# Constant products on TensorE between the steps of a graph kernel's walk

## The chip, the core and the metric

One core of one Trainium2 chip runs the whole kernel. The metric is the device time of one execution in microseconds. Engines are named as the profile does: PE is TensorE (PEld its weight loads), DVE is VectorE, ACT is ScalarE, POOL is GpSimd, SP is SyncE.

## What is computed

A layer over 6250 nodes of width 256 with 100,000 edges: a mean over neighbours with a dense layer, linear attention with four memory slots, and a top-2 mixture of eight experts.

```python
xn = _layernorm(x, axis=-1)
x = x + _L0_gnn_ref(xn, edge_index, W, b) + _L0_mix_ref(xn[None], ...)[0]
x = x + _L0_ffn_ref(_layernorm(x, axis=-1)[None], Wr, br, ln_g, ln_b, W1, b1, W2, b2)[0]
...
# gnn: neigh_mean = segment_sum(x[src], dst) / max(deg, 1); relu(concat([x, neigh_mean]) @ W + b), normed
# mix: q, k, v = rmsnorm(x) @ w_qkv; softmax(k) over nodes, softmax(q) over channels;
#      context = k v^T with memory slots; out = rmsnorm(context q @ w_out + b_out) + x
# ffn: two of eight experts for each node by a softmax router; layernorm, W1, gelu, W2, weighted sum
```

## The kernel before

The program is written by hand for each engine, with semaphores between them; each engine runs its instructions in the order in which they are written. A stretch ahead of the walk normalizes the nodes, makes z (the nodes times the neighbours' half of W) and builds the edge tables. Behind the walk come the routing (nine units of up to six tiles of 128 nodes) and the experts (56 tiles of 256 tokens).

**The walk** sums z over each node's neighbours. It has 832 steps of 128 edges in 104 unrolled blocks of eight; the blocks are numbered here from 0. For each step POOL gathers 128 rows of z by an indirect DMA into `G_half[half]` (L647), where the half alternates with the block; DVE builds the 0/1 matrices S for four steps at a time (L1177); PE multiplies S by the gathered rows into one of four banks (L1612; in fp32, two instructions a product); DVE adds the bank to the accumulator of its tile of nodes (L1193). The waits that tie them:

- POOL, once in four steps (L644): `until(pool, s["p_ready"], step - 2 * STEP_BLOCK + S_GROUP)`, that is, PE is through with the four steps of two blocks before that lie in the place to be overwritten.
- PE, once in four steps: the four gathers have landed and S is built. At each step: DVE has added step - 4, which had the same bank.

**Other work hangs on the steps as hooks**, on PE and on DVE, in the order of the step after which it stands. Blocks 0 to 47 make k and v of one tile each (`kv`, behind step 6, L1620). At block 48 PE, DVE and ACT exchange some small results for the softmax over the nodes. Blocks 48 to 53 add the context (`ctx_mm`, behind step 7). Blocks 54 to 102 mix the output of one tile each: `qu` ahead of step 0 (q and a dense product, L1654), on DVE the softmax of q, `turn_q` behind step 5 (a transpose, L1659), `mix_out` behind step 7 (L1664). Their tile of x comes by SP's queue (`xTs`, one buffer), in line with stores, loads of the experts' weights, and in blocks 63 to 95 parts of W2, which DVE splits (L403, L404). Blocks 70 to 77 also fold the layer norm's offset into the experts' bias: `bfold` behind step 3 and behind step 6 on PE (L1669, into bank 5), fetched by DVE behind steps 4 and 7 (L1292). After block 77 PE waits for the last fetch and transposes the result (L1688).

Bank 7 takes M2 once and the mixed output of each tile; bank 6 takes transposes in its first 128 columns.

Of the kernel before, what the change touches and what calls it, by code (L numbers as in the profile page):

```python
# [10 lines left out]
ALU = mybir.AluOpType  # L11
# [4 lines left out]
P = 128  # L16
N = 6250
D = 256
# [49 lines left out]
def until(eng, sem, value):  # L68

    if isinstance(value, int) and value <= 0:  # L70
        return
    eng.wait_ge(sem, value)
# [22 lines left out]
def blocks(body, first, end):  # L95

    for i in range(first, end):
        body(i, i % 2, i // 2)


def build_program(nc, x, src, dst, gnn_W, gnn_b, w_qkv, mem_kv, w_out, b_out, g_out, g_pre,
                  Wr, br, ln_g, ln_b, W1, b1, W2, b2, out):
    ctx = ExitStack()
    with ctx:  # L104
        def sb(name, shape, dt=F32):
            return ctx.enter_context(nc.sbuf_tensor(name, shape, dt))
# [7 lines left out]
        def sem(name):  # L114
            return ctx.enter_context(nc.semaphore(name))
# [23 lines left out]
        def lend(stage, n):  # L139

            at = taken[stage]
            taken[stage] += n
            if stage != "a":
                assert at + n <= EXPERTS * HC * D - LATE
                return w2s[:, LATE + at:LATE + at + n]
            if at + n <= LATE:
                return w2s[:, at:at + n]
            at = max(at, LATE)
            taken[stage] = at + n
            at += NT * KVW - LATE  # L150
            assert at + n <= EXPERTS * DC * HIDDEN
            return w1s[:, at:at + n]
# [58 lines left out]
        before = sb("before", [P, P], BF16)  # L211
        ones_b = sb("ones_b", [P, P], BF16)
# [18 lines left out]
        qT_s = lend("b", HID)  # L231
        o_s = lend("b", D)
# [6 lines left out]
        bg_bc, bo_bc, go_bc, M2, sB = (lend("b", D) for _ in range(5))  # L239
# [98 lines left out]
        bank = [ctx.enter_context(nc.psum_tensor(f"bank{i}", [P, 512], F32)) for i in range(8)]  # L338
# [15 lines left out]
        s = {n: sem(n) for n in names}  # L354
# [9 lines left out]
        def part(it, half):  # L364

            return 2 * it + half if not isinstance(it, int) or it else 1
# [591 lines left out]
        def _(dve):  # L958
# [306 lines left out]

            def b_o1(t):
                dve.wait_ge(s["o_mm"], t + 1)
                dve.tensor_tensor(o_s, bank[7][:, 0:D], bo_bc[:, :], ALU.add).then_inc(s["o_evac"], 1)

            def b_o2(t):  # L1270
                dve.wait_ge(s["o_nrm"], t + 1)
# [265 lines left out]
        def _(pe):  # L1537
# [62 lines left out]
            pe.wait_ge(pair["z_ready"][0], UN + 1)  # L1600
            pe.wait_ge(s["tables_ready"], 2)

            def walk(i, half, turn, hooks={}):
                if -1 in hooks:
                    hooks[-1]()
                for k in range(STEP_BLOCK):
                    step = STEP_BLOCK * i + k
                    if k % S_GROUP == 0:
                        pe.wait_ge(g_in[half][k // S_GROUP], 16 * S_GROUP * (turn + 1))
                        pe.wait_ge(s["s_built"], 2 * i + k // S_GROUP + 1)  # L1610
                    until(pe, s["acc_done"], step - 3)
                    pe.matmul(bank[k % 4][:, 0:ACCW], S_half[half][:, k // S_GROUP, k % S_GROUP, :], G_half[half][:, k, :], start=True, stop=True).then_inc(s["p_ready"], 1)  # L1612
                    if k in hooks:
                        hooks[k]()

            def kv(t):
                pe.wait_ge(s["xa_in"], 16 * (t + 1))
                until(pe, s["kv_act"], t)
                for c in range(DC):
                    m = pe.matmul(bank[4][:, 0:2 * HID], xTs[:, c * P:(c + 1) * P], w_kv[:, c, :], start=(c == 0), stop=(c == DC - 1))  # L1620
                m.then_inc(s["kv_mm"], 1)
# [2 lines left out]
            kv(NT - 1)  # L1624
            pe.wait_ge(s["kv_dve"], NT)
            pe.transpose(bank[6][:, 0:P], kmax, ident[:, :]).then_inc(s["kmaxT"], 1)
            pe.wait_ge(s["km_ready"], 1)
            pe.transpose(bank[6][:, 0:P], kmaxb, ident[:, :]).then_inc(s["kmaxrowT"], 1)
            pe.wait_ge(s["mk_exp"], 1)
            pe.matmul(bank[5][:, 0:HID + 2], mkT[:, :], mv1[:, :], start=True, stop=False, skip_group_check=True)  # L1630

            def ctx_mm(g, nt=8, rows=P, last=False):
                pe.wait_ge(s["ek_exp"], g + 1)
                if g == 0:
                    pe.wait_ge(s["kv_act"], NT)
                for j in range(nt):
                    m = pe.matmul(bank[5][:, 0:HID + 2], ek[0:rows, j, :],
                                  kv_all[0:rows, ds(8 * g + j, 1), HID:KVW].rearrange("p o w -> p (o w)"),
                                  start=False, stop=last, skip_group_check=True)
                m.then_inc(s["ctx_mm"], 1)  # L1640
            A2 = NT - 1
            blocks(lambda i, h, turn: walk(i, h, turn, {7: lambda: ctx_mm(i - A2)}), A2, A2 + 6)
            ctx_mm(6, 1, TAIL, True)
            pe.wait_ge(s["ctx_ready"], 1)
            pe.transpose(bank[6][:, 0:P], ctxs, ident[:, :]).then_inc(s["ctxT_mm"], 1)
            pe.wait_ge(s["ctxT_ready"], 1)
            pe.matmul(bank[7][:, 0:D], ctxT, w_outs, start=True, stop=True).then_inc(s["M2_mm"], 1)
            pe.wait_ge(s["M2_ready"], 1)

            def qu(t):  # L1650
                pe.wait_ge(s["xb_in"], 16 * (t + 1))
                until(pe, s["qu_evac"], t)
                for c in range(DC):
                    m = pe.matmul(bank[4][:, 0:HID + D], xTs[:, c * P:(c + 1) * P], w_qu[:, c, :], start=(c == 0), stop=(c == DC - 1))  # L1654
                m.then_inc(s["qu_mm"], 1)

            def turn_q(t):
                pe.wait_ge(s["q_ready"], t + 1)
                pe.transpose(bank[6][:, 0:P], q_s, ident[:, :]).then_inc(s["qT_mm"], 1)  # L1659

            def mix_out(t):
                pe.wait_ge(s["qT_sb"], t + 1)
                until(pe, s["o_evac"], t)
                pe.matmul(bank[7][:, 0:D], qT_s, M2[:, :], start=True, stop=True).then_inc(s["o_mm"], 1)  # L1664

            def bfold(e, n):
                until(pe, s["bf_evac"], 2 * e + n)
# [6 lines left out]
            def b_hooks(t):  # L1674
                return {-1: lambda: qu(t), 5: lambda: turn_q(t), 7: lambda: mix_out(t)}
# [11 lines left out]
            for c in range(HC):  # L1687
                m = pe.matmul(bank[5][:, c * EXPERTS:(c + 1) * EXPERTS], bacc[0:EXPERTS, c * P:(c + 1) * P], ident[0:EXPERTS, 0:EXPERTS],  # L1688
                              start=True, stop=True)
            m.then_inc(s["b1_mm"], 1)  # L1690
            blocks(lambda i, h, turn: walk(i, h, turn, b_hooks(i - B0)), B0 + 24, B0 + NT)
            walk(B0 + NT, (B0 + NT) % 2, (B0 + NT) // 2)
            blocks(lambda i, h, turn: walk(i, h, turn), B0 + NT + 1, BLOCKS)
# [3 lines left out]
            def r_turn(it, b, nt=RT):  # L1697
                for half in range((nt + 2) // 3):
                    pe.wait_ge(s["pay_x"], part(it, half))
                    for tt in range(3 * half, min(3 * half + 3, nt)):  # L1700
                        at = (tt - 3 * half) % 2 * D
                        for c in range(DC):
                            m = pe.transpose(bank[2 * half + (tt - 3 * half) // 2][:, at + c * P:at + (c + 1) * P],
                                             pay[b][:, tt, c * P:(c + 1) * P], ident[:, :])
                    m.then_inc(s["xT_mm"], 1)

            def r_logits(it, nt=RT):
                for half in range((nt + 2) // 3):
                    pe.wait_ge(s["xT_ready"], part(it, half))
                    for tt in range(3 * half, min(3 * half + 3, nt)):  # L1710
                        for c in range(DC):
                            m = pe.matmul(bank[6][:, tt * EXPERTS:(tt + 1) * EXPERTS], xT6[:, tt, c * P:(c + 1) * P], Wr_s[:, c, :],
                                          start=(c == 0), stop=(c == DC - 1))
                m.then_inc(s["lg_mm"], 1)

            def r_rank(it, nt=RT):

                pe.wait_ge(s["pick_ready"], it + 1)
                for tt in range(nt):
                    to = bank[5][:, tt * EXPERTS:(tt + 1) * EXPERTS]  # L1720
                    pe.matmul(to, before[:, :], picked[:, tt, :], start=True, stop=False)
                    for b in range(tt):
                        pe.matmul(to, ones_b[:, :], picked[:, b, :], start=False, stop=False)
                    m = pe.matmul(to, ones_b[:, :], cnt[:, :], start=False, stop=True)
                m.then_inc(s["rank_mm"], 1)

            def route(it, b, before=RT, nt=RT):
                r_rank(it - 1, before)
                r_turn(it, b, nt)
                r_logits(it, nt)  # L1730
# [118 lines left out]
```

## Time and profile before

| | us |
|---|---|
| median of three runs | 2110.39 |
| lowest and highest | 2104.68, 2117.97 |
| the profiled execution, device time | 2110.33 |
| its span, first to last instruction | 2108.5 |

| engine | busy us | share | instructions |
|---|---|---|---|
| PE | 1550.1 | 74% | 8874 |
| DVE | 1348.3 | 64% | 3673 |
| ACT | 796.7 | 38% | 1603 |
| POOL | 1221.7 | 58% | 1204 |

The mean granted clock of TensorE is 0.872 of full speed. The walk's gathers start at 117.7 us and the last at 1196.3; routing follows to about 1360, and from about 1412 on the experts keep PE busy to the end. A share of busy time is an average over these stages, so each stage is read by itself: by its lines, and by what ended an engine's idle time.

### The profile page before, as it was taken

Reading aid. Unit: us, or ns where it says so; the run is one execution under the profiler, and the core shown is the slowest. Engines: PE = TensorE matmul, PEld = TensorE weight load, DVE = VectorE, ACT = ScalarE, POOL = GpSimd, SP = SyncE. Lnnn points to the kernel's source line nnn. Section 1 sums busy time; section 2 is a strip of 40 time slices with the busy share of each in tenths; the row PEclk is TensorE's granted clock in tenths of the full one; section 3 lists DMA queues with packets and bytes.
Section 4 is the critical chain, followed back from the end, with each engine's and each line's share of the span. In section 5 each row is a group of like instructions: output and inputs, shape, how many; then the busy total and the mean of one; then the engine's idle time right before and its main releaser. Section 6 shows DMA issues by size and latency. Waiting matters only on the chain. (4 is left out here: it accounts for less than half of the span.)

```text
span 2108.5 us, 33844 instructions
## 1 busy us (share of the span) xinstructions
PE 1550.1 (74%) x8874; PEld 1290.8 (61%) x8875; DVE 1348.3 (64%) x3673; ACT 796.7 (38%) x1603; POOL 1221.7 (58%) x1204
## 2 busy tenths in 40 slices
PE   2856666666666676886775544429999999999996
PEld 2644444444455454444443434429999999999996
DVE  7854444444445778988886887516666666666663
ACT  0200000000001333334443376426666666666663
POOL 4467777777777777777777536622333333333333
PEclk8978888888888889999899855559999999999998
DMA  8843333333333677767776567364555555555554
GB/s 227 278 145 115 115 116 116 116 117 115 116 116 100 202 251 221 232 214 226 227 233 211 148 221 267 132 183 121 133 124 136 131 131 129 132 131 132 127 135 85
DMA packets 207232, 337.72 MB, mean 160 GB/s; under 512 B 34084, under 2 KB 151353, under 8 KB 206118
## 3 DMA queue, kind: packets, MB, share of 16 engines
q0 software_dynamic: 78912, 205.54, 35.9%
q1 hardware_dynamic: 118592, 128.08, 19.3%
q10 hardware_dynamic: 9638, 3.13, 0.7%
q8 instruction: 29, 0.48, 0.1%
q14 instruction: 61, 0.50, 0.1%
HBM read 250.75 MB, written 86.68 MB: 160 GB/s over the span
## 5 line engine op out<-in xcount | busy, mean ns | idle before, releaser
L1193 DVE TENSOR_TENSOR acc_lent<-acc_lent,bank 128x258 f32 x832 | 349.6, 420 | 338.1 <-PE bank L1612 299.3
L647 POOL DMA_INDIRECT G<-z_d,edge_tabs_lent x416 | 412.7, 992 | 136.2 <-issue 110.6
L647 POOL DMA_INDIRECT w2s_lent<-z_d,edge_tabs_lent x416 | 409.9, 985 | 130.6 <-issue 111.2
L1612 PE MATMUL bank<-G,S_lent 128*128 128x258 f32 x832 | 266.0, 459 | 137.3 <-DMA G<-z_d,edge_tabs_lent 122.3
L1612 PE MATMUL bank<-w2s_lent 128*128 128x258 f32 x832 | 263.1, 454 | 121.7 <-DMA w2s_lent<-z_d,edge_tabs_lent 108.0
L1612 PEld LDWEIGHTS bank<-G,S_lent 128*128 128x128 f32 x832 | 177.5, 226 | 210.4 <-DMA G<-z_d,edge_tabs_lent 137.7
L698 POOL DMA_INDIRECT out_dram<-G,acc_lent x112 | 180.5, 1611 | 211.9 <-DVE G L1505 129.9
L1612 PEld LDWEIGHTS bank<-w2s_lent 128*128 128x128 f32 x832 | 174.9, 223 | 196.0 <-DMA w2s_lent<-z_d,edge_tabs_lent 131.8
L1484 DVE TENSOR_TENSOR acc<-w1s,acc 128x512 fp32r<-128x512 f32 x224 | 154.8, 692 | 195.7 <-ACT acc L927 156.8
L1792 PE MATMUL bank<-w2s,acc 128*128 x896 | 262.5, 293 | 1.8 <-DMA edge_tabs<-w2lo_d 1.8
L940 ACT ACTIVATE G<-bank,acc_lent 128x256 f32<-128x256 f32 x448 | 188.3, 471 | 197.2 <-PE bank L1771 110.8
L1769 PE MATMUL bank<-acc 128*128 128x256 f32 x896 | 258.2, 288 | 4.7 <-DVE acc L1492 2.4
L1771 PE MATMUL bank<-acc 128*128 128x256 f32 x896 | 254.0, 283 | 0.0
L1770 PE MATMUL bank<-acc 128*128 128x256 f32 x896 | 253.7, 283 | 0.0
L1794 PE MATMUL bank<-w2s,acc 128*128 x896 | 252.7, 282 | 0.0
L809 ACT ACTIVATE w1s<-bank,r 128x256 f32<-128x256 f32 x49 | 23.3, 475 | 480.2 <-PE bank L1620 480.2
L1769 PEld LDWEIGHTS bank<-acc 128*128 128x128 f32 x896 | 170.8, 191 | 5.3 <-DVE acc L1484 2.7
L1771 PEld LDWEIGHTS bank<-acc 128*128 128x128 f32 x896 | 171.5, 191 | 0.0
L1770 PEld LDWEIGHTS bank<-acc 128*128 128x128 f32 x896 | 171.3, 191 | 0.0
L1792 PEld LDWEIGHTS bank<-w2s,acc 128*128 128x128 f32 x896 | 170.0, 190 | 2.0 <-issue 2.0
L1794 PEld LDWEIGHTS bank<-w2s,acc 128*128 128x128 f32 x896 | 168.4, 188 | 0.0
L1525 DVE TENSOR_TENSOR acc<-G,acc 128x512 fp32r<-128x512 f32 x224 | 154.2, 688 | 8.0 <-ACT acc L950 8.0
(278 smaller groups left out, 2859.7 us busy)
## 6 DMA issues: line engine op xcount, KB each, us to landing
S<-w2lo_d POOLq DMA_DIRECT2D x56, 512.0 KB, 3.8
edge_tabs<-w2lo_d POOLq DMA_DIRECT2D x56, 512.0 KB
acc_lent<-bucket_d SPq DMA_DIRECT2D x56, 266.0 KB, 2.9
xTs<-xnT_d SPq DMA_DIRECT2D x98, 128.0 KB, 2.5
bu_d<-w2s_lent SPq DMA_DIRECT2D x98, 128.0 KB, 2.2
w2s_lent<-bu_d SPq DMA_DIRECT2D x14, 768.0 KB, 7.2
w1s<-in_L_ffn_W_dram SPq DMA_DIRECT2D x8, 1024.0 KB, 6.3
w2s_lent<-in_L_ffn_W_dram SPq DMA_DIRECT2D x32, 256.0 KB, 5.7
```

Source lines behind the costliest of these rows:

```text
L647: pool.indirect_dma_start(out=G_half[half][:, k, 0:D], out_offset=None, in_=z_d[:, :], in_offset=bass.IndirectOffsetOnAxis(ap=srcT[:, step ...
L698: pool.indirect_dma_start(out=out[:, :], out_offset=bass.IndirectOffsetOnAxis(ap=nid[par][:, j:j + 1], axis=0), in_=ys[par][:, j, :], in_o ...
L940: g = act.activation(raw[q % 2][:, k * MT:(k + 1) * MT], bank[q][:, k * MT:(k + 1) * MT], ACT.Gelu, bias=b1c[1 - par][:, 2 * q + k:2 * q + ...
L1193: dve.tensor_tensor(to, to, bank[k % 4][:, 0:ACCW], ALU.add).then_inc(s["acc_done"], 1)
L1484: dve.tensor_tensor(w1lo[:, :, cols].bitcast(F32R), w1_part(e, q), w1hi[:, :, cols], ALU.subtract).then_inc(s["w1_ready"], 1)
L1525: dve.tensor_tensor(hlo[:, cols].bitcast(F32R), raw[q % 2], hhi[:, cols], ALU.subtract).then_inc(s["h_split"], 1)
L1612: pe.matmul(bank[k % 4][:, 0:ACCW], S_half[half][:, k // S_GROUP, k % S_GROUP, :], G_half[half][:, k, :], start=True, stop=True).then_inc( ...
L1769: pe.matmul(to, hi, x_hi, start=(k == 0), stop=False)
L1770: pe.matmul(to, hi, x_lo, start=False, stop=False)
L1771: m = pe.matmul(to, lo, x_hi, start=False, stop=(k == DC - 1))
L1792: pe.matmul(to[j], hi, w_hi, start=False, stop=False, skip_group_check=True)
L1794: m = pe.matmul(to[j], lo, w_hi, start=False, stop=(c == HC - 1), skip_group_check=True)
```

## The change

Two kinds of constant products are added on PE, whose results nobody reads. `keep_busy` makes eight of 128 x 128 by 128 x 512 columns in bf16 into bank 7; it stands behind steps 3 and 7 of each block of the walk, after the hook of that step. `follow` makes one of 128 columns, behind steps 3, 5 and 7 of each block (ahead of the hook), and behind each of PE's signals at block 48, at the end of the context, behind the fold's transposes, and in the routing (each half of the transposes, the logits, the ranks). So that bank 7 is free for them, the mixed output goes to bank 6, columns 128 to 383.

```diff
             def b_o1(t):
                 dve.wait_ge(s["o_mm"], t + 1)
-                dve.tensor_tensor(o_s, bank[7][:, 0:D], bo_bc[:, :], ALU.add).then_inc(s["o_evac"], 1)
+                dve.tensor_tensor(o_s, bank[6][:, P:P + D], bo_bc[:, :], ALU.add).then_inc(s["o_evac"], 1)
...
+            def follow(spare=7):
+
+                pe.matmul(bank[spare][:, 0:P], before[:, :], ones_b[:, :], start=True, stop=True)
+
+            def keep_busy():
+
+                for _ in range(8):
+                    pe.matmul(bank[7][:, :], before[:, :], ones_b[:, :].rearrange("p (o n) -> p o n", o=1).to_broadcast([P, 4, P]),
+                              start=True, stop=True)
+
             def walk(i, half, turn, hooks={}):
...
                     pe.matmul(bank[k % 4][:, 0:ACCW], S_half[half][:, k // S_GROUP, k % S_GROUP, :], G_half[half][:, k, :], start=True, stop=True).then_inc(s["p_ready"], 1)
+                    if k in (3, 5, 7):
+                        follow()
                     if k in hooks:
                         hooks[k]()
+                    if k in (3, 7):
+                        keep_busy()
...
             pe.transpose(bank[6][:, 0:P], kmax, ident[:, :]).then_inc(s["kmaxT"], 1)
+            follow()
...
             pe.matmul(bank[7][:, 0:D], ctxT, w_outs, start=True, stop=True).then_inc(s["M2_mm"], 1)
+            follow(4)
             pe.wait_ge(s["M2_ready"], 1)
...
-                pe.matmul(bank[7][:, 0:D], qT_s, M2[:, :], start=True, stop=True).then_inc(s["o_mm"], 1)
+                pe.matmul(bank[6][:, P:P + D], qT_s, M2[:, :], start=True, stop=True).then_inc(s["o_mm"], 1)
...
             m.then_inc(s["b1_mm"], 1)
+            follow()
...
                     m.then_inc(s["xT_mm"], 1)
+                    follow()
...
                 m.then_inc(s["lg_mm"], 1)
+                follow()
...
                 m.then_inc(s["rank_mm"], 1)
+                follow()
```

## Rows read from the trace of the kernel before

**Rows 1.** The page, 40 equal slices of the span: granted clock, tenths.
```profile
PEclk8978888888888889999899855559999999999998
```

**Rows 2.** Busy time by stretch: the fold blocks; columns on the first line.
```profile
core 0: us, PE busy (x) PEld busy (x) DVE busy (x) ACT busy (x) POOL busy (x), PEclk, DMA share, GB/s
...
856.00:934.00 78.00, 70.53 (x226) 32.81 (x225) 72.32 (x194) 28.39 (x51) 59.99 (x60) 1.00 0.72 225
```

**Rows 3.** Line L647, the gathers: durations in ns, then idle time before them.
```profile
L647 POOL DMA_INDIRECT G<-z_d,edge_tabs_lent x416: 952/957/1971, 117.7 to 1186.1; - x139
L647 POOL DMA_INDIRECT w2s_lent<-z_d,edge_tabs_lent x416: 952/957/1418, 128.0 to 1196.3; - x139
...
  issue: 221.8, 728
  PE bank L1612: 35.2, 103
```

**Rows 4.** Timeline, PE, a k and v block: start, us, ..., [idle before].
```profile
411.91 2.01 PE L1612 MATMUL bank<-G,S_lent 128*128 128x258 f32 x8 [0.72 <-DMA G<-z_d,edge_tabs_lent]
416.88 2.95 PE L1612 MATMUL bank<-G,S_lent 128*128 128x258 f32 x6 [2.96 <-DMA G<-z_d,edge_tabs_lent]
...
420.83 0.60 PE L1612 MATMUL bank<-G,S_lent 128*128 128x258 f32 x2
```

**Rows 5.** Timeline, DVE, the add of that block's step 7.
```profile
421.56 0.42 DVE L1193 TENSOR_TENSOR acc_lent<-acc_lent,bank 128x258 f32 x1 [1.18 <-PE bank L1612]
```

**Rows 6.** Timeline, PE, a fold block from its step 0 to the next.
```profile
882.01 1.91 PE L1612 MATMUL bank<-w2s_lent 128*128 128x258 f32 x8
...
885.66 1.14 PE L1612 MATMUL bank<-w2s_lent 128*128 128x258 f32 x4
...
888.40 1.88 PE L1669 MATMUL bank<-w1s,small 128*8 128x512 f32 x4 [0.82 <-DVE w2s_lent L1292]
...
892.47 1.03 PE L1612 MATMUL bank<-G,S_lent 128*128 128x258 f32 x4
```

**Rows 7.** Timeline, DVE, the same block.
```profile
882.74 0.42 DVE L1193 TENSOR_TENSOR acc_lent<-acc_lent,bank 128x258 f32 x1 [0.31 <-PE bank L1612]
...
887.28 0.42 DVE L1193 TENSOR_TENSOR acc_lent<-acc_lent,bank 128x258 f32 x1
887.61 0.73 DVE L1292 SCALAR_TENSOR_TENSOR w2s_lent<-bank,ident,w2s_lent 8x512 f32<-8x512 f32 x1
```

**Rows 8.** Timeline, PE, the end of block 77 and what follows.
```profile
932.62 0.59 PE L1664 MATMUL bank<-w2s_lent 128*128 128x256 f32 x2
934.50 2.49 PE L1688 MATMUL bank<-ident,w2s_lent 8*128 8x8 f32 x16 [1.28 <-DVE w2s_lent L1292]
936.92 2.93 PE L1654 MATMUL bank<-w2s_lent,xTs 128*128 128x384 f32 x4
939.64 3.78 PE L1612 MATMUL bank<-G,S_lent 128*128 128x258 f32 x10
```

**Rows 9.** Timeline, PE, block 97, whose first four steps POOL waits for.
```profile
1142.69 2.96 PE L1612 MATMUL bank<-w2s_lent 128*128 128x258 f32 x10
```

**Rows 10.** Timeline, POOL, the gathers behind blocks 78 and 97.
```profile
944.36 0.96 POOL L647 DMA_INDIRECT G<-z_d,edge_tabs_lent  x1 [0.30 <-issue]
...
1146.03 0.96 POOL L647 DMA_INDIRECT w2s_lent<-z_d,edge_tabs_lent  x1 [4.12 <-PE bank L1612]
```

**Rows 11.** Timeline, PE, the experts' bias product and its neighbours.
```profile
1700.86 0.28 PE L1771 MATMUL bank<-acc 128*128 128x256 f32 x1
1700.98 0.39 PE L1780 MATMUL bank<-brows,acc_lent 128*128 128x512 bf16 x1
...
1701.33 0.28 PE L1793 MATMUL bank<-S,acc 128*128 128x256 f32 x1
```

**Rows 12.** Waits in the routing: total us, times, longest us.
```profile
DVE xTs L1370 <- PE bank L1712: 27.1, 6, 14.0
```

**Rows 13.** Timeline, PE, a block with splits.
```profile
837.96 1.56 PE L1654 MATMUL bank<-w2s_lent,xTs 128*128 128x384 f32 x4 [1.09 <-DMA xTs<-xnT_d]
839.36 1.91 PE L1612 MATMUL bank<-w2s_lent 128*128 128x258 f32 x8
```

**Rows 14.** Timeline, DVE, its first add of the block of rows 13.
```profile
841.00 0.41 DVE L1193 TENSOR_TENSOR acc_lent<-acc_lent,bank 128x258 f32 x1
```

More of the change, by code:

```diff
@@ L1705, in r_turn @@
                     m.then_inc(s["xT_mm"], 1)
+                    follow()
             def r_logits(it, nt=RT):
@@ L1714, in r_logits @@
                 m.then_inc(s["lg_mm"], 1)
+                follow()
             def r_rank(it, nt=RT):
@@ L1725, in r_rank @@
                 m.then_inc(s["rank_mm"], 1)
+                follow()
             def route(it, b, before=RT, nt=RT):
```

## The prediction

> **What bounds the kernel now.** I read the page's slices first, for the stages and the granted clock; then the line of the walk's gathers, for the pace; then the timelines of PE in one block of each part, for the room in which added products can run; last the places where POOL waits for PE.
>
> The slices show 160 to 1204 us as the walk; PE's clock there is between its two levels, 0.8 to 1.0 of full speed (2.4 GHz), and half (1.2 GHz) in the routing behind it [rows 1]. The reader is to see next that the walk goes at POOL's pace: a gather takes 0.957 us, and POOL sits idle before nearly every one for the same 0.30 us (221.8 us over 728), so 832 gathers need at least 832 x 1.26 = 1046 of the 1080 us between the first and the last. For PE it waits 35.2 us over 103 times; 102 of these are the usual 0.30, one is 4.12 us [rows 3, 10]. So PE's speed is worth nothing in the walk as it stands. What counts is how far PE may fall behind: gather k of block i+2 overwrites what step k of block i reads, and POOL asks for this once in four steps.
>
> PE's room differs by part. With k and v it has plenty: four steps take 2.01 us, then it idles 2.96 us for gathers [rows 4]. In the eight blocks that fold the bias (70 to 77, counted from 0) it has none: a block goes from 882.01 to 892.47, 10.46 us, with one wait of 0.82 us, at full clock [rows 2, 6]. POOL has about that pace, so there PE keeps its distance, but cannot make up any.
>
> **The wide products.** Each block of eight steps gets 16 of 512 bf16 columns. The trace has one of that form, L1780: it starts at 1700.98, the next but one at 1701.33; less the 0.12 that the product between costs (as 1700.86 to 1700.98), that is 0.23 us [rows 11]. Bounds: 0.12, the 256 columns beside it, and 0.45, an fp32 instruction of as many columns in the fold (four from 888.40 on take 1.88) [rows 6, 11]. I take 0.23, as it is the same form at the same clock: 1.84 us for eight. The Trainium skill, page "TensorE: Matmul & The Clock Gate", section "Wait — 56ns, not 53.3ns?", has 215.7 ns between two such products at the full clock; by it the sum below would be 7 x 16 x 0.0143 = 1.6 us less.
>
> With k and v: eight behind step 3 end at 411.91 + 2.01 + 0.08 + 1.84 = 415.84, before the gathers of 416.88. The second half, 416.88 to 421.43, ran slow behind the idle time; with 1.0 us of idle instead of 2.96 I expect the full clock and room for the second eight before the next block's gathers, 10.1 us after 411.91. Even 1.3 us late would cost nothing, since one block late is not late for POOL. Cost 0; what covers it is POOL's 10.1 us a block.
>
> Plain blocks with splits: eight behind step 7 fall into PE's wait of 1.09 us for x, so that q and u start some 1.84 + 0.08 - 1.09 = 0.8 us late. DVE takes up the new block at 841.00 without having waited for PE, 1.64 us after step 0 began (839.36) [rows 13, 14], where 0.73 is enough (882.01 to 882.74) [rows 6, 7]: 0.9 us of cover. The eight behind step 3 run while DVE is busy. Cost 0, bound above 0.8 us a block.
>
> The fold blocks pay. Added: 16 x 0.23 + 3 small ones x 0.08 = 3.92 us. Taken off: the wait of 0.82, in which PE waits for DVE to fetch the first fold. Step 4 now starts 5.57 us into the block (885.66 - 882.01, + 0.08 + 1.84); DVE has it 0.73 later and is through with the first fold 1.06 after that (887.28 to 888.34), at 7.4; PE gets there at 7.2, so 0.2 of the wait is left [rows 6, 7]. Steps 4 and 5 took 1.14 from 885.66 with a wait for q at their end, where 2.01 / 2 do [rows 4, 6]: 0.14 more that goes. So 0.77 is saved. A block becomes 13.6 us, + 3.15. Seven blocks (70 to 76): **+22.0**.
>
> Block 77 and the way out: its first eight cost 1.84 + 0.24 - 0.77 = + 1.3. Its second eight replace the wait of 1.28 us (934.50): + 0.56, + 0.08. q and u behind it took 2.72 at the half clock (936.92 to 939.64), against 1.40 at full (837.96 to 839.36): - 1.32 if the eight keep the clock up [rows 8, 13]. Together **+0.6**. The first four steps of block 78 (eight of the ten instructions from 939.64 on, 8/10 x 3.78 = 3.02) ran at the half clock, where 2.01 do [rows 4, 8]: **-1.0**. POOL had something left there: the gather of 944.36 came 1.70 us after those steps (939.64 + 3.02), and the hand-over to a waiting POOL takes 0.97 (1142.69 + 8/10 x 2.96 = 1145.06, to 1146.03): **-0.7** [rows 8 to 10]. POOL's stall in the fold: 22.0 + 0.6 - 1.0 - 0.7 = **20.9 us**. It is not won back, as POOL has no faster pace than 1.26 us.
>
> Later: at 1146.03 POOL waits 4.12 us, because PE waited for x; PE comes there with the 0.7 less that was used up: **+0.7** [rows 10]. The last four steps at the walk's end run at the full clock: **-0.9**, an estimate from the 2.95 for six instructions at half and 2.01 for eight at full clock, halved because part ran at full [rows 4].
>
> **The small ones.** 128 bf16 columns: between 0.03 (an 8-column product, estimated from the 0.12 of 256 columns) and 0.23; I take 0.08 at full clock, 0.16 at half. Do they bring the signal sooner? With PE idle behind it, step 7 of the k and v block starts at 420.83 and DVE at 421.56, 0.73; with PE busy behind it, 882.01 and 882.74, 0.73 [rows 4 to 7]. So no gain. In the routing they stand behind the transposes and ahead of the logits that DVE waits for: about 0.16 in each of nine units, with those of the ranks **+1**; below, 0.
>
> **Bank 7 to bank 6** for the mixed output: same size, the same waits; the transpose of q goes to the other columns and is copied out before. Cost 0.
>
> Sum: 20.9 + 0.7 - 0.9 + 1 = 21.7 us. The profiled execution took 2110.3 (span 2108.5 and 1.8 around it), the median is 2110.4: **2132 us**.
>
> **The rivals.**
> A, as summed: 2132, its own range 2124 to 2140. For it: PE's timeline in the fold, without room.
> B, covered: the wide ones cost near 0.12 each. Then a fold block grows by 1.92 + 0.24 - 0.77 = 1.4, seven by 9.8, the stall is 9.8 + 0.6 - 1.0 - 0.7 = 8.7: 2120. Where a block grows by under 0.16 us, 7 x 0.16 = 1.1 is eaten up by the 1.0 + 0.7 - 0.6 on the other side: from there on no stall is left, and the time is that of before or, with the 0.9 at the end, a little under it (2109): no slower. Against it: one product in the trace at 0.23.
> C, more than the fold: the 0.8 us of lateness isn't covered in the blocks with splits behind the fold, 17 of them: + 13.6, and the stall of 1146.03 grows: 2146. For it: a cover of 0.9 against 0.8. If the clock stayed low beside them, 2160.
> D, faster: the routing, 5 in the slices of the clock throughout [rows 1]. If the small ones brought it up, PE's transposes and logits would shorten. DVE waited 27.1 us in 6 for the logits, 14.0 of them at the start [rows 12], so 13 are to be had: with A 2119, with B 2107. It decides only from 22 us on. Against it: three small products in a unit of six tiles add little to what PE does there.
> E, the clock is worth what the low level took: mean 0.872, so 2108.5 x 0.128 / 0.5 = 540 us at half. Half of it back is 270: 1840. The Trainium skill, same page, section "Terms", prices the low clock so, as throttled time times (1 - K/N). By that rule the walk would shorten; the trace disagrees, as POOL's 0.957 + 0.30 us per gather does not depend on PE.
>
> **How the numbers follow.** A 0.48, B 0.21, C 0.24, D 0.03, E 0.01; 0.03 for what I don't see. About 1% (2089 to 2131.5) is what a measurement of this kernel can tell from no change; half of A lies on either side of its upper end. Faster: D and E, 0.04. Slower: 0.24 + 0.24 + 0.02 = 0.50. Within: the rest, 0.46. The range reaches over B's better half and A to the nearer part of C: 2107 to 2148.
>
> **What would show it.** POOL's line of gathers should show a wait for PE of some 20 us in all between 860 and 960, and elsewhere none but that of about 1165. PE's fold block should be 13.6 us, wide products 0.23 apart. The clock should be 1.0 all along the walk and half in the routing. Blocks with k and v should still take POOL's 10.1 to 10.3 us. Wrong if: fold blocks stay at 10.5 (B), blocks with splits take over 10.6 (C), the routing shortens (D).

## The result and the profile after

| | before | after |
|---|---|---|
| median of paired runs, us | 2114.19 | 2132.36 |
| lowest and highest, us | 2104.68, 2122.69 | 2126.28, 2137.98 |
| the profiled execution, us | 2110.33 | 2131.87 |
| its span, us | 2108.5 | 2130.1 |
| walk, first gather to last, us | 1078.6 | 1099.1 |
| last gather to the first transpose of the routing, us | 21.8 | 21.8 |
| routing, first transpose to last, us | 134.8 | 134.9 |

The ratio of the paired runs is 1.0085, 95% interval 1.0063 to 1.0107: 18 us slower, of which the interval leaves 13 to 23. Nearly all of it lies in the walk.

The page after, busy time of PE and POOL and the clock's slices, which answer to [rows 1]:

```profile
PE 1794.8 (84%) x10891; PEld 1398.6 (66%) x10892; DVE 1352.8 (64%) x3673; ACT 796.5 (37%) x1603; POOL 1220.0 (57%) x1204
...
PEclk8989999999999999999999955559999999999998
```

The busy time of stretches, after: k and v, the fold blocks, the routing (the columns are on the first line):

```profile
core 0: us, PE busy (x) PEld busy (x) DVE busy (x) ACT busy (x) POOL busy (x), PEclk, DMA share, GB/s
160.00:610.00 450.00, 374.21 (x1705) 233.28 (x1706) 213.46 (x480) 20.90 (x44) 343.38 (x351) 1.00 0.39 116
...
870.00:945.00 75.00, 73.71 (x286) 36.20 (x285) 54.89 (x144) 21.21 (x39) 46.37 (x48) 1.00 0.59 182
...
1226.00:1384.00 158.00, 73.81 (x539) 68.05 (x539) 113.10 (x601) 97.51 (x239) 90.22 (x92) 0.52 0.61 208
```

The added products did what they look like: the clock is at its upper level through k and v, where it was 0.83 before, and it stays at the lower one in the routing. In the fold PE is busy for 73.7 of 75 us, and POOL, the walk's pacemaker, for 46.4 only. There the pacemaker has changed hands.

The line of the gathers, as in [rows 3]:

```profile
L647 POOL DMA_INDIRECT G<-z_d,edge_tabs_lent x416: 951/957/1714, 118.3 to 1206.7; - x139
L647 POOL DMA_INDIRECT w2s_lent<-z_d,edge_tabs_lent x416: 951/957/1472, 128.6 to 1217.4; - x139
...
  issue: 237.8, 768
  PE bank L1622: 41.5, 63
```

A gather still takes 0.957 us in the median: the clock of PE doesn't touch that. POOL waits for PE fewer times (63 for 103) and for longer. Where, its timeline shows (start, length of one, idle before and what ended it):

```profile
889.05 0.95 POOL L647 DMA_INDIRECT G<-z_d,edge_tabs_lent  x1 [1.88 <-PE bank L1622]
...
902.27 0.95 POOL L647 DMA_INDIRECT w2s_lent<-z_d,edge_tabs_lent  x1 [3.19 <-PE bank L1622]
...
915.49 0.95 POOL L647 DMA_INDIRECT G<-z_d,edge_tabs_lent  x1 [3.18 <-PE bank L1622]
...
962.55 0.95 POOL L647 DMA_INDIRECT G<-z_d,edge_tabs_lent  x1 [2.66 <-PE bank L1622]
...
1165.66 0.95 POOL L647 DMA_INDIRECT w2s_lent<-z_d,edge_tabs_lent  x1 [6.36 <-PE bank L1622]
```

Once a block from 902 to 942 it waits 3.2 us where 0.30 is usual, on the way out of the fold in smaller parts, and once more at 1165.66, where it waited 4.12 before [rows 10]. The eight waits of over 1 us between 889 and 963 make 20.5 us, 18 more than eight usual ones. The first gather of block 72 starts 0.4 us later than before, that of block 80 18.2 us later; the last gather 21.1 us later.

PE in a fold block after (block 74; the one of [rows 6] is block 73):

```profile
904.86 1.91 PE L1622 MATMUL bank<-G,S_lent 128*128 128x258 f32 x8
...
908.57 1.90 PE L1610 MATMUL bank<-ones_b,before 128*128 128x512 bf16 x8
910.31 1.04 PE L1622 MATMUL bank<-G,S_lent 128*128 128x258 f32 x4
...
912.17 1.88 PE L1688 MATMUL bank<-w1s,small 128*8 128x512 f32 x4 [0.21 <-DVE w2s_lent L1292]
...
918.08 1.25 PE L1622 MATMUL bank<-w2s_lent 128*128 128x258 f32 x5
```

The block takes 918.08 - 904.86 = 13.22 us for 10.46, with 0.21 us of idle time left. Eight wide products last from 908.57 to 910.31, 1.74 us: 0.2175 each.

### The profile page after: what moved, and what is told of

The parts are those of the page before. It is cut to its first block and busy times, and to the rows that moved or that the text cites. A ratio compares the mean times of both kernels' runs of the same rounds, so it can differ in the third digit from the quotient of the medians.

```text
span 2130.1 us, 37878 instructions
## 1 busy us (share of the span) xinstructions
PE 1794.8 (84%) x10891; PEld 1398.6 (66%) x10892; DVE 1352.8 (64%) x3673; ACT 796.5 (37%) x1603; POOL 1220.0 (57%) x1204
## 5 line engine op out<-in xcount | busy, mean ns | idle before, releaser
L647 POOL DMA_INDIRECT w2s_lent<-z_d,edge_tabs_lent x416 | 412.2, 991 | 142.0 <-issue 119.0
L647 POOL DMA_INDIRECT G<-z_d,edge_tabs_lent x416 | 408.6, 982 | 147.0 <-issue 118.8
L1610 PE MATMUL bank<-ones_b,before 128*128 128x512 bf16 x1664 | 394.4, 380 | 0.0
L1610 PEld LDWEIGHTS bank<-ones_b,before 128*128 128x128 bf16 x1664 | 156.5, 98 | 180.3 <-issue 9.7
L1622 PE MATMUL bank<-G,S_lent 128*128 128x258 f32 x832 | 220.8, 396 | 55.7 <-DMA G<-z_d,edge_tabs_lent 55.5
L1622 PE MATMUL bank<-w2s_lent 128*128 128x258 f32 x832 | 219.8, 394 | 49.7 <-DMA w2s_lent<-z_d,edge_tabs_lent 49.6
L1622 PEld LDWEIGHTS bank<-G,S_lent 128*128 128x128 f32 x832 | 153.0, 195 | 113.9 <-DMA G<-z_d,edge_tabs_lent 69.0
L1622 PEld LDWEIGHTS bank<-w2s_lent 128*128 128x128 f32 x832 | 152.0, 194 | 109.4 <-DMA w2s_lent<-z_d,edge_tabs_lent 75.7
L1815 PEld LDWEIGHTS bank<-w2s,acc 128*128 128x128 f32 x896 | 169.8, 189 | 1.9 <-issue 1.9
```

Source lines behind the costliest of these rows:

```text
L647: pool.indirect_dma_start(out=G_half[half][:, k, 0:D], out_offset=None, in_=z_d[:, :], in_offset=bass.IndirectOffsetOnAxis(ap=srcT[:, step ...
L1610: pe.matmul(bank[7][:, :], before[:, :], ones_b[:, :].rearrange("p (o n) -> p o n", o=1).to_broadcast([P, 4, P]), start=True, stop=True)
L1815: pe.matmul(to[j], hi, w_hi, start=False, stop=False, skip_group_check=True)
```

## The experiments

Two lengths in the walk tell most of them apart, both from the starts of POOL's gathers in one profiled execution each: from block 72 to block 80 (the fold and its end), and from block 97 to block 99 (the place of the wait in [rows 10]). "Both" is their sum against before. Experiment 6 is left out of the table, as it is slower in nearly every block. "PE's distance" at a block is the time from the end of its first four steps on PE to the start of POOL's first gather of the block two further on, which overwrites what they read: what PE may still fall behind before POOL has to wait.

| kernel | 72 to 80 | 97 to 99 | both | ratio, 95% interval |
|---|---|---|---|---|
| before | 83.5 | 24.5 | | |
| the change | 101.3 | 26.8 | +20.1 | 1.0085 [1.0063, 1.0107] |
| 1: no wide ones in the fold | 87.0 | 27.5 | +6.6 | 1.0001 [0.9988, 1.0014] |
| 2: wide ones in the fold alone | 97.4 | 29.3 | +18.7 | 1.0088 [1.0073, 1.0104] |
| 3: small ones alone | 84.3 | 27.4 | +3.8 | 1.0019 [1.0005, 1.0032] |
| 4: wide ones in blocks 70 to 73 | 93.8 | 28.6 | +14.5 | 1.0063 [1.0050, 1.0076] |
| 5: four instead of eight | 86.5 | 29.0 | +7.5 | 1.0056 [1.0036, 1.0076] |
| 7: wide ones in the routing | 83.6 | 24.8 | +0.4 | 0.9989 [0.9977, 1.0001] |
| 8: late loads | 83.2 | 20.3 | -4.5 | 0.9972 [0.9960, 0.9984] |
| 9: small ones and late loads | 83.8 | 20.3 | -3.8 | 0.9983 [0.9970, 0.9996] |
| 10: the change and late loads | 99.8 | 20.3 | +12.1 | 1.0062 [1.0043, 1.0082] |
| 11: late loads, wide in the routing | 83.4 | 20.9 | -3.7 | 0.9963 [0.9949, 0.9977] |

**1. The wide products everywhere but in the fold.**

```diff
-                    if k in (3, 7):
+                    if k in (3, 7) and not 70 <= i <= 77:
                         keep_busy()
```

> The change without the wide products in the eight fold blocks (70 to 77); all else of it stays. Theory (the time is made in the fold blocks alone): fold blocks back at 10.5 us, no wait of POOL for PE between 860 and 960, ratio to the kernel before 0.999 to 1.002. Rival (wide products also make the blocks with splits late, 0.8 us in each of 17): blocks with splits slower, ratio about 1.006. If the granted clock of the walk were worth time, the ratio would be under 0.995, as the clock stays at 1.0 in the k and v blocks.

Measured: 1.0001 [0.9988, 1.0014]. Two things follow. With the mean clock at 0.933, as high as in the whole change, the walk is no faster. And 96 blocks with sixteen wide products each cost nothing that can be measured (at most 3 us, the end of the interval), those with splits among them. Its profiled execution is its longest (2122 us against a median of 2117; hence the 6.6 in the table). Most of its fold blocks are back at 10.58 us, but POOL waits for PE 3.17 us at 950.80, where no wait was expected. PE's timeline shows a reason:

```profile
871.71 0.33 PE L1678 MATMUL bank<-ident,w2s_lent 128*128 128x128 f32 x1 [1.33 <-DVE w2s_lent L1264]
...
873.30 3.54 PE L1688 MATMUL bank<-w1s,small 128*8 128x512 f32 x4 [0.82 <-DVE w2s_lent L1292]
...
885.54 1.88 PE L1688 MATMUL bank<-w1s,small 128*8 128x512 f32 x4 [0.82 <-DVE w2s_lent L1292]
```

The same four instructions took 3.54 us once and 1.88 a block later. Both stand behind a wait of 0.82 us; the slow ones, at a granted clock of 0.52 (1.00 a block later), also had a wait of 1.33 us for the turn of q shortly before, which the later block doesn't have. So the lower level does cost in the fold, 1.7 us at a time, where it happens. In the profiled execution of before it didn't [rows 2].

**2. Eight wide products in the fold blocks and nothing else** (with the mixed output in bank 6).

```diff
+                    if k in (3, 7) and 70 <= i <= 77:
+                        keep_busy()
```

> The kernel before (with the output moved to bank 6) and the wide products in the eight fold blocks alone; no small products. Theory: a fold block takes 13.0 us (13.2 less 0.2 for the small ones), POOL waits for PE some 17 us in the fold, ratio 1.007 to 1.010. Rival (the rest of the walk pays too): 1.002 to 1.005.

Measured: 1.0088 [1.0073, 1.0104], at a mean clock of 0.865. Eight blocks of 104 carry the price of the whole change. A fold block takes 13.05 us, as expected. POOL's waits for PE of over 1 us make 17.0 us in the fold and on the way out, as expected. The price is split in another way than in the whole change: from 72 to 80 it is 13.9 us for 17.8, behind block 97 4.8 for 2.3.

**3. The small products alone.**

```diff
                     if k in (3, 5, 7):
                         follow()
...
-                    if k in (3, 7):
-                        keep_busy()
```

> The change without any wide product; the small ones stay. Theory (a signal comes no sooner for a product behind it, and PE has room for them): 0.999 to 1.002, a fold block some 0.1 us longer. Rival 1 (signals come sooner): PE to DVE shorter than 0.73 us, ratio under 0.997. Rival 2 (they lie ahead of the logits in the routing): routing 1 to 3 us longer, 1.001 to 1.003.

Measured: 1.0019 [1.0005, 1.0032], 4 us, at the upper end of what was expected. Signals don't come sooner: from step 7 to DVE's add it is 0.73 us in the blocks with k and v, as before. The routing is 134.8 us, as before, so the cost isn't there. A fold block in its profile:

```profile
898.33 1.91 PE L1622 MATMUL bank<-G,S_lent 128*128 128x258 f32 x8
...
904.73 1.88 PE L1686 MATMUL bank<-w1s,small 128*8 128x512 f32 x4 [0.82 <-DVE w2s_lent L1292]
...
908.91 1.91 PE L1622 MATMUL bank<-w2s_lent 128*128 128x258 f32 x8
```

10.58 us, 0.12 more than before. And POOL at block 99:

```profile
1153.06 0.95 POOL L647 DMA_INDIRECT w2s_lent<-z_d,edge_tabs_lent  x1 [7.47 <-PE bank L1622]
```

7.47 us, against 4.12. PE's distance at block 96 is 3.8 us here, 6.9 before, so a late x behind it costs POOL more. That led to experiments 8 to 10. That the small products took this distance is not shown: 0.12 us in each of eight blocks make 1 us, and in experiment 9, which has them too, it is 6.3.

**4. Wide products in the first four fold blocks, small ones everywhere.**

```diff
-                    if k in (3, 7):
+                    if k in (3, 7) and 70 <= i <= 73:
                         keep_busy()
```

> The change with wide products in the first four fold blocks only (70 to 73); the small ones stay everywhere. PE then falls behind by 4 x 2.75 = 11 us by block 74. Theory (what PE loses in the fold comes out in full, since the way out of the fold used up POOL's distance already in the kernel before): POOL waits for PE some 10 us between 880 and 970, in two places, ratio 1.0045 to 1.006. Rival (the distance of 6.9 to 8.8 us that POOL has at block 70 takes up the first part): some 4 us, ratio 1.001 to 1.003.

Measured: 1.0063 [1.0050, 1.0076], 13 us. Half of the blocks cost nearly three quarters of the price: what they take of PE's distance isn't given back in the four that follow, as there PE has no room (74 to 76 take 10.58 us each). POOL's waits of over 1 us between 880 and 970 come to 10.7 us, as expected; the 4.1 behind block 97 stand beside them.

**5. Four wide products instead of eight, everywhere.**

```diff
-                for _ in range(8):
+                for _ in range(4):
```

> The whole change with four wide products instead of eight at every place. Theory (the price is what PE cannot make up in the fold blocks): with eight a fold block grew from 10.46 to 13.22 us, 16 x 0.2175 + 0.25 of small ones less 0.98 of PE's waits that vanish. With eight fewer wide products it adds 8 x 0.2175 + 0.25 = 1.99 and saves some 0.75 of the waits, so a block is about 11.7 us, and the stall is 7 x 1.24 less 1.5 to 3 of distance = 6 to 7 us: ratio 1.003 to 1.0045, less than half of what eight cost (1.0085). Rival (four hide in the 0.82 us of wait and in the distance): 1.000. Rival (half the number, half the price): 1.0043; the two are told apart by the block's length, 11.7 against 11.84, hardly by the time.

Measured: 1.0056 [1.0036, 1.0076], more than expected. The block is as short as expected, even shorter:

```profile
902.44 1.91 PE L1622 MATMUL bank<-G,S_lent 128*128 128x258 f32 x8
...
908.88 1.88 PE L1688 MATMUL bank<-w1s,small 128*8 128x512 f32 x4 [0.21 <-DVE w2s_lent L1292]
...
913.93 1.25 PE L1622 MATMUL bank<-w2s_lent 128*128 128x258 f32 x5
```

11.49 us. POOL pays in two places: 3.0 us at the end of the fold (86.5 - 83.5), less than the 6 to 7 expected, and 4.5 behind block 97, more than the 3 at most that the bounds left for it. Together 7.5 us; the 11.8 by the ratio (7.6 to 16) are more, and where the rest lies isn't shown.

**6. Sixteen wide products everywhere but in the fold.**

```diff
-                for _ in range(8):
+                for _ in range(16):
...
-                    if k in (3, 7):
+                    if k in (3, 7) and not 70 <= i <= 77:
```

> The whole change with sixteen wide products instead of eight at every place outside blocks 70 to 77, and none inside them. Theory (outside the fold the eight were hidden by POOL's pace): sixteen are too many for that cover. A block with k and v then holds about 4.0 us of steps, 0.9 of k and v, 32 x 0.2175 = 7.0 and 0.2 of small ones, 12.1 us, against POOL's 10.2; plain blocks and those with splits some 12.4 against 10.3. Nearly 100 blocks at 1.9 to 2.1 us more are 190 to 210 us: ratio 1.085 to 1.10, and POOL waits for PE in every block. Rival (PE's room outside the fold is far more than the eight used): under 1.02.

Measured: 1.0816 [1.0783, 1.0849], 172 us, in two executions; a little less than expected. POOL in the blocks with k and v:

```profile
402.57 0.95 POOL L647 DMA_INDIRECT w2s_lent<-z_d,edge_tabs_lent  x1 [1.50 <-PE bank L1622]
...
414.05 0.95 POOL L647 DMA_INDIRECT G<-z_d,edge_tabs_lent  x1 [1.51 <-PE bank L1622]
```

A block takes 414.05 - 402.57 = 11.48 us, for POOL's 10.3. So the cover outside the fold is real and has an end, between sixteen and thirty-two wide products a block. The expectation's 12.1 us was too long by 0.6: the eight steps take 3.5 us of PE, not 4.0.

**7. The kernel before with the wide products in the routing only.**

```diff
                 m.then_inc(s["lg_mm"], 1)
+                keep_busy()
...
                 m.then_inc(s["rank_mm"], 1)
+                keep_busy()
```

> The kernel before, with eight wide products behind the logits and eight behind the ranks of every routing unit and nowhere else, so that the clock goes up where it was half throughout. Theory (POOL's stores and DVE's chain set the routing's pace; DVE waited 27.1 us for PE, 14 of them at the start, before any wide product): at most 13 us of 135 to be had, and likely 0 to 5: ratio 0.994 to 1.002. Rival (PE's half clock is on the path of the routing): PE's work of 72 us in the routing's 135 would fall by half, up to 36 us less: 0.983.

Measured: 0.9989 [0.9977, 1.0001], no difference that is certain. The routing before, and in this kernel (columns as in the stretches above):

```profile
1212.00:1347.00 135.00, 61.45 (x443) 57.25 (x443) 103.20 (x551) 90.14 (x220) 76.78 (x77) 0.51 0.65 220
```

```profile
1213.00:1345.00 132.00, 91.95 (x566) 58.76 (x567) 104.04 (x547) 90.08 (x222) 74.26 (x77) 0.68 0.67 228
```

The clock rose from 0.51 to 0.68 and the first transpose to the last took 133.9 us for 134.8. DVE is the busiest engine there (103 us of 135) and keeps its pace. Rival D of the prediction is not worth 13 us even where the clock does come up: 2 us by the ratio, 5 at the end of its interval.

**8. The kernel before with loads moved on SP's queue.** The place behind block 97, seen on PE and on SP's queue, before:

```profile
1125.32 0.43 SPq L494 DMA_DIRECT2D w2lo_d<-w2s_lent  x1
1129.33 0.37 SPq L519 DMA_DIRECT2D w2s_lent<-bu_d  x1
...
1131.36 0.75 SPq L474 DMA_DIRECT2D xTs<-xnT_d  x1
```

```profile
1139.97 2.93 PE L1654 MATMUL bank<-w2s_lent,xTs 128*128 128x384 f32 x4 [9.32 <-DMA xTs<-xnT_d]
```

SP stands for 3.6 us at the wait on the stores of the split rows, then issues four loads for the routing, and only then x for block 97, which lands 8.6 us after its issue. PE idles 9.32 us.

```diff
-            sp.wait_ge(s["w2_out"], 32 * EXPERTS * SPLITS)
...
-            load_ub(0, 0, u_first, b_first, FIRST)
-            load_ub(1, FIRST, u6[1][:, 0:SECOND, :], b6[1][:, 0:SECOND, :], SECOND)
             for t in range(SPLIT_END + 1, NT - 1):
                 io_b(t)
+                if t == SPLIT_END + 2:
+                    sp.wait_ge(s["w2_out"], 32 * EXPERTS * SPLITS)
+                    load_ub(0, 0, u_first, b_first, FIRST)
+                if t == SPLIT_END + 4:
+                    load_ub(1, FIRST, u6[1][:, 0:SECOND, :], b6[1][:, 0:SECOND, :], SECOND)
```

> The kernel before, with the wait on the stores of the split rows and the two loads for the routing moved on SP's queue from ahead of the inputs of the last blocks with tiles to behind two and four of them. Theory (the stall of 4.12 us behind block 97 comes from that block's x being late, as SP's queue stood at that wait): the stall goes and the walk is 3 to 5 us shorter: ratio 0.998 (0.9965 to 0.9985). Rival (x is late for another reason, or the routing's loads then come late instead): 0.9995 to 1.003.

Measured: 0.9972 [0.9960, 0.9984], 6 us faster. SP's queue and PE then:

```profile
1127.62 0.43 SPq L494 DMA_DIRECT2D w2lo_d<-w2s_lent  x1
1128.10 0.49 SPq L474 DMA_DIRECT2D xTs<-xnT_d  x1
```

```profile
1133.93 2.03 PE L1655 MATMUL bank<-w2s_lent,xTs 128*128 128x384 f32 x4
```

x is asked for at once, PE doesn't wait, and the two blocks take 20.3 us, POOL's pace.

**9. The small products with the late loads.** The edits of 3 and 8 together.

> The small products alone, as in the run of them that gave 1.0019, with the late loads of the run that gave 0.9972. Theory (the small ones cost 0.25 us in each fold block, which uses up 3 us of PE's distance; that is paid where x of block 97 is late, where POOL then waited 7.47 us against 4.12): with x in time there is no such wait, and the small ones cost at most the 1 to 1.4 us of the wait on the way out of the fold: 0.997 to 0.998. Rival (the small ones cost their 4 us somewhere else in the program): 0.999.

Measured: 0.9983 [0.9970, 0.9996], between the theory's 0.997 to 0.998 and the rival's 0.999, so it doesn't decide. The wait behind block 97 is gone here too (20.3). Against the late loads alone the small ones now cost 0.0011, against 0.0019 without them; the intervals are wider than the difference. In the profiles the extra wait of 7.47 - 4.12 is gone; that the rest of the 4 us is paid in the fold, or anywhere in particular, is not shown.

**10. The whole change with the late loads.** The edit of 8 in the changed kernel.

> The whole change with the late loads. Theory (the whole change pays 17.5 us in the fold, which the loads cannot touch, and 6.36 at block 97, which they take away): 1.0085 less 6.36 / 2114 = 1.0055, with 1.0045 to 1.0065 as its bounds. Rival (the loads' gain needs the distance that the fold has used up): 1.0085. Rival (with full clock everywhere and no late x, the change is free after all): under 1.002.

Measured: 1.0062 [1.0043, 1.0082]. The second place is mended, the first is not: 72 to 80 still takes 99.8. That the change would be free but for the late x is refuted.

**11. The late loads, and wide products in the routing.** The edits of 7 and 8 together.

> The late loads and the wide products in the routing together, a version meant to beat both kernels. Theory (two places that do not touch each other: 0.9972 and 0.9989): 0.996, with 0.995 to 0.9975 as its bounds, about 2106 us beside a before of 2114. Rival (the gain in the routing, 0.9977 to 1.0001, is none): 0.9972.

Measured: 0.9963 [0.9949, 0.9977], median 2108.66 beside 2115.46: faster than both kernels. What the routing adds to the late loads can't be told from nothing.

## Why the prediction was right, and where it missed

The forecast was 2132 and the median is 2132.36, but part of that is luck. The sum was 21.7 us on a before of 2110.4; measured it is 18 us (13 to 23) on a before of 2114.2 in the paired runs. In the two profiled executions the spans differ by 21.6, but the terms of the sum come to 20.2 of it: 3.1 too much in the fold and 0.9 in the routing were nearly made up by 1.6 too little behind block 97 and 0.9 at the end. Term by term in these executions (POOL's stall in the fold is summed from the rows between the wide product and it, with seven fold blocks):

| term | predicted | measured |
|---|---|---|
| a wide product in the fold | 0.23 | 0.2175 |
| a fold block | +3.15 | +2.76 |
| block 77 and the way out | +0.6 | -0.46 |
| first four steps of block 78 | -1.0 | -1.4 |
| distance left to POOL there | -0.7 | -0.6 |
| POOL's stall in the fold | 20.9 | 17.8 |
| stall behind block 97 | +0.7 | +2.3 |
| end of the walk | -0.9 | 0 |
| small ones in the routing | +1 | +0.1 |

**What bounds the walk** held: POOL's pace outside the fold, PE's in it. Experiments 1 and 2 show it from both sides; blocks with k and v take 10.3 us after as before (412.5 for the first forty, 410.5 before). The clock reached its upper level in the walk (0.97 to 1.00 by stretches, where 1.0 throughout was forecast), for nothing: rival E is out. The Trainium skill, page "TensorE: Matmul & The Clock Gate", section "Terms", prices the low clock as throttled time times (1 - K/N). The trace disagrees, since the mean clock went from 0.872 to 0.935 and the time went up: outside the fold PE's work was not on the path.

**The wide product** was 0.23 by one row of the experts, 0.2175 in the fold (1.74 / 8). The Trainium skill, page "TensorE: Matmul & The Clock Gate", section "Wait — 56ns, not 53.3ns?", has 215.7 ns between two such products at the full clock; the trace agrees within 1%. Rival B (0.12) is out.

**The fold block** was mis-sized by 0.4. The wide ones took 3.47, not 3.68. The small ones cost 0.12 (experiment 3: 10.58 against 10.46), not 0.24, since the one behind step 3 fits into time that the block had anyway: from step 0 to the first product of the fold it is 1.83 us before (882.01 to 883.84) and 1.89 after (904.86 to 906.75). The wait that vanished was 0.61 as predicted (0.82 to 0.21), and steps 4 and 5 with the turn of q gave back 0.2 instead of 0.14: 3.47 + 0.12 - 0.61 - 0.2 = 2.8. That the 0.61 came out is luck in part: by the rows PE would get to the second fold 7.35 us into the block at the least (5.57, and 1.92 less 0.14 from step 4 on), not at 7.2, and hardly any wait would be left. Measured, step 4 starts at 5.45 and PE is there at 7.1. The sum also took seven blocks to be alike. Block 70 grew by 1.87 only: before, it took 11.35 us, as PE idled 0.90 us in it for the turn of q, and that wait vanished too.

**The way out** had the wrong sign. PE's timeline after, from block 77 to 78:

```profile
944.51 1.91 PE L1622 MATMUL bank<-w2s_lent 128*128 128x258 f32 x8
...
956.54 1.95 PE L1707 MATMUL bank<-ident,w2s_lent 8*128 8x8 f32 x16
...
958.48 1.51 PE L1673 MATMUL bank<-w2s_lent,xTs 128*128 128x384 f32 x4
959.83 1.91 PE L1622 MATMUL bank<-G,S_lent 128*128 128x258 f32 x8
```

15.31 us for 15.77. Besides the 0.4 of the fold, the sum had left out that the sixteen small transposes shorten as well: 1.88 us to the product behind them, where before it was 2.42 from start to next start [rows 8]. It counted the clock's gain on q and u (1.35 us after, 1.40 predicted) and on the steps, not on the transposes between.

**Distance brought along** had no term. PE began block 70 of this execution 2.3 us later than in the one before, POOL's gathers 0.7 later. That carries 1.6 us into the sum: from PE's block 70 to its block 78 it is 107.8 us for 89.9, + 17.9; with the 1.6, the - 1.4 and the - 0.6, 17.5 of POOL's 17.8. In experiment 10 PE came in with nearly the distance of before (8.9 us ahead of the gather at block 70, for 9.2, and 7.4 in the profile after), and its 72 to 80 is 99.8 instead of 101.3. Whether the wide products ahead of the fold hold PE back is not shown: in the profiles with nothing added ahead of the fold this distance is anywhere from 6.7 us (experiment 8) to 11.3 (experiment 11).

**Behind block 97** the step "PE comes there with the 0.7 less that was used up" failed. Before, PE regained distance from block 78 to 96: it was through with the first four steps of block 96 6.9 us ahead of the gather that overwrites them (1125.1 to the gather of 1131.96, the first of block 98). After, it is 5.1. The difference that counts is the one at the place where x is late, not the one left at block 78. Experiments 3 and 5 show the same term at 7.47 and 8.03 us, and experiment 8 shows where it comes from. In all eight profiles with the late x and POOL's usual pace, the distance at block 96 and the wait behind block 97 add up to 10.4 to 12.4 us: 7.5 and 4.8 in experiment 7, 1.5 and 8.9 in experiment 2. What an execution brings there scatters, though: 4.8 to 7.6 us with nothing added in the walk (before, experiments 7, 8 and 11), 1.5 to 6.3 with added products (experiment 6 aside). That these use up distance is likely by this, but how much of the 2.3 is theirs is not shown. By the medians the late loads give 5.9 us without the change and 4.9 with it, which the noise doesn't tell apart.

**The end of the walk** gained on PE (the last step ends 6.9 us after the start of the last gather, for 7.6), and lost it on DVE, which gets the first of the last four steps no sooner (5.6 us after that start, 5.5 before) and then adds at its own pace: its last add starts 8.4 us after it in both. The sum has no term for what came ahead of that: from block 99 to the last gather it is 51.7 us for 50.3, which is as much as the terms leave of the 21.6.

**The small ones in the routing** cost nothing there. They cost about 4 us by experiment 3, in the walk as far as it could be seen.

Rival C is out: with sixteen wide products each, the blocks with splits still run at POOL's pace (from block 80 to 97 176.3 us, before 177.2), and experiment 1 measures no cost. Rival D is out by the clock, and by experiment 7.

## What to carry to other kernels

An engine that isn't the bound can take idle work for free only while it has room in each stretch; a stretch without room pays for nearly all of it (2.76 of 3.59 us a fold block here, the rest being idle time that vanished), so find the few blocks where it is already busy end to end, and leave them out. Distance between two engines is a budget that carries over: what one stretch uses up, a late transfer 200 us later can charge again (8.9 us for 4.1 in experiment 2), so cost every place where the distance is cashed in, not just the first. And a faster clock is worth only what its engine's work is worth on the path: here nothing, while moving a wait and four loads behind an input on a queue gave 0.3%.

## What the runs showed that was not expected

- A wait of 0.82 us between products of the fold can be followed by the lower clock for the next four instructions (3.54 for 1.88 us, experiment 1, where a wait of 1.33 us stood shortly before) or not (a block later). Wide products outside the fold didn't prevent it.
- 1664 wide products and 245 us more of PE's busy time leave the median gather at 0.957 us. In the last five blocks the gathers take longer in sum, though: from block 99 to the last gather it is 51.7 to 52.3 us in the three profiles with eight wide products behind steps 3 and 7 there (the change, experiments 1 and 10), and 49.7 to 51.0 in the others, experiment 6 aside. Why is not shown.
- The transfer of x takes 8.6 us from issue to landing behind the four loads for the routing; the median for that line is 5.6, the least 1.9.
